# Releasing the front half of a ring slot ahead of its low parts, in a three-layer CIN kernel

## What was changed

A new semaphore `front_used` counts groups whose last native matmul (or, where a group has none, the last matmul ahead of its low ones) has been done. The product of a group now waits for it and for `zl_ready` of the group three back. The wait for `group_used` stands ahead of GpSimd's subtraction and ahead of VectorE's own, which write the low parts. The first groups, `RING` to `RING + NATIVE_GROUPS` - 1, keep the old wait ahead of the product.

```diff
--- before.py
+++ after.py
@@ -297,6 +297,7 @@
         zxl_ready = sem("zxl_ready")
         pick_banks = (zx_ps[:, 0, :], zx_ps[:, 1, :], x_ps[:], y_ps[3][:])
         z_fifth_ready = sem("z_fifth_ready")
+        front_used = sem("front_used")
         group_used = sem("group_used")
         x_ready = {layer: sem(f"x{layer}_ready") for layer in (1, 2)}
         results_ready = {layer: sem(f"results{layer}_ready") for layer in (1, 2, 3)}
@@ -584,6 +585,8 @@
                     if is_native(q):
                         continue
                     slot, (native, end, by_dve) = slot_of(i, k), parts_of(layer, g)
+                    if not isinstance(q, int) or q >= RING:
+                        pool.wait_ge(group_used, q - (RING - 1))
                     pool.wait_ge(zh_ready, q - NATIVE_GROUPS + 1)
                     nc.gpsimd.tensor_tensor(zl[:, slot, 0:end - native, :], z[:, slot, native:end, :],
                                             zh[:, slot, 0:end - native, :].bitcast(F32), ALU.subtract
@@ -665,7 +668,11 @@
                         dve.wait_ge(b_loaded, (c - HALVED + 1) * (16 * B_DMAS))
                     factor = a_ps[:, half, :]
                     dve.wait_ge(a_in_psum[layer][half], c + 1)
-                if not isinstance(q, int) or q >= RING:
+                if not isinstance(q, int) or q >= RING + NATIVE_GROUPS:
+
+                    dve.wait_ge(zl_ready, q - (RING - 1) - NATIVE_GROUPS)
+                    dve.wait_ge(front_used, q - (RING - 1) - NATIVE_GROUPS)
+                elif q >= RING:
                     dve.wait_ge(group_used, q - (RING - 1))
 
                 if is_native(q):
@@ -702,6 +709,8 @@
 
                 pos, layer, g, q, e = step
                 slot, (native, end, by_dve) = slot_of(i, k), parts_of(layer, g)
+                if not isinstance(q, int) or q >= RING:
+                    dve.wait_ge(group_used, q - (RING - 1))
                 dve.wait_ge(zxh_ready, e + 1)
                 nc.vector.tensor_tensor(dve_part("low", pos, slot, end - native), zx_ps[:, ZX_BANK[pos], :],
                                         dve_part("high", pos, slot, end - native).bitcast(F32), ALU.subtract
@@ -843,13 +852,14 @@
                     if by_dve:
                         pe.wait_ge(zxh_ready, e + 1)
                         for weights in (wh, wl):
-                            nc.tensor.matmul(y, weights[layer][:, x_weights, :], dve_part("high", pos, slot, x_part),
-                                             start=False, stop=False)
+                            mm = nc.tensor.matmul(y, weights[layer][:, x_weights, :], dve_part("high", pos, slot, x_part),
+                                 start=False, stop=False)
                     if layer == 1:
                         pe.wait_ge(z_front_ready, c + NATIVE_GROUPS)
                     for t in range(native):
-                        nc.tensor.matmul(y, w_raw[layer][:, natives.index((g, t)), :], z[:, slot, t, :],
-                                         start=False, stop=False)
+                        mm = nc.tensor.matmul(y, w_raw[layer][:, natives.index((g, t)), :], z[:, slot, t, :],
+                                              start=False, stop=False)
+                    mm.then_inc(front_used, 1)
                     last = g == GROUPS[layer] - 1
                     pe.wait_ge(zl_ready, q - NATIVE_GROUPS + 1)
                     for t, w in places:
```

## The computation

```python
def _cin(x0, conv_params, split_flags):
    B, _, D = x0.shape
    x = x0
    results = []
    for (W, b), split in zip(conv_params, split_flags):
        h = x.shape[1]
        z = jnp.einsum('bhd,bmd->bhmd', x, x0).reshape(B, h * x0.shape[1], D)
        xk = jax.nn.relu(jnp.einsum('oc,bcd->bod', W, z) + b[None, :, None])
        if split:
            half = xk.shape[1] // 2
            x, xk = (xk[:, :half], xk[:, half:])
        else:
            x = xk
        results.append(xk)
    return jnp.sum(jnp.concatenate(results, axis=1), axis=2)
...
pooled = _cin(sparse_embed, [(W1, b1), (W2, b2), (W3, b3)], [True, True, False])
return pooled @ Wo.T + bo
```

## The kernel as it stood

| | |
|---|---|
| median of three runs | 480.1 us |
| the profiled execution, its time and its span | 480.12 us, 478.3 us |
| TensorE (PE) busy | 458.2 us, 96% |
| VectorE (DVE) busy | 438.5 us, 92% |
| GpSimd (POOL) busy | 406.6 us, 85% |
| ScalarE (ACT) busy | 338.1 us, 71% |
| granted TensorE clock, mean | 0.986 of full speed |
| 16 DMA engines, mean rate | 157 GB/s |

### Profiler output for the unedited kernel

The page is one execution under the profiler, slowest core; times in us unless marked ns, Lnnn a source line. Parts: engine busy times, 40 slices in busy tenths (PEclk is TensorE's granted clock), DMA queues, the critical chain, the costliest instruction groups (busy, mean ns, idle before and its releaser), DMA issues.

```text
span 478.3 us, 6074 instructions
## 1 busy us (share of the span) xinstructions
PE 458.2 (96%) x1652; PEld 307.0 (64%) x1652; DVE 438.5 (92%) x428; ACT 338.1 (71%) x437; POOL 406.6 (85%) x148
## 2 busy tenths in 40 slices
PE   6996789999999999999999999999999999999997
PEld 2353566666766767666666667667666767666674
DVE  0589888999999999999999999999999999998997
ACT  3465976876958587785858687685868768586772
POOL 0143798998989899898989989898999989898995
PEclk8798999999999999999999999999999999999999
DMA  8896497999996949597794959699594953821100
GB/s 206 217 252 136 107 225 161 210 206 192 203 194 152 220 106 223 118 211 153 167 225 105 226 110 223 127 192 203 131 224 107 233 109 77 176 46 43 36 8 2
DMA packets 22272, 74.89 MB, mean 157 GB/s; under 512 B 5715, under 2 KB 5715, under 8 KB 18036
## 3 DMA queue, kind: packets, MB, share of 16 engines
q1 hardware_dynamic: 22260, 74.74, 71.6%
HBM read 59.51 MB, written 0.00 MB: 124 GB/s over the span
## 4 chain that ended last, share of the span: by engine, by line
POOL 42%; issue 24%; DVE 15%; PE 6%; ACT 5%; DMA 4%; SPq 3%; POOLq 0%; DVEq 0%
POOL zl L588 42%; DVE z L637 9%; DMA shifted<-xt_dram 4%; ACT zh L502 3%; DVE zx_ps L637 2%; PE y_ps L857 1%; SPq L368 1%; PE y_ps L815 1%; DVE pooled L604 1%; PE y_ps L851 1%; SPq L337 1%; ACT a_ps L436 1%; DVE zl_fourth L706 1%; DVE a_rep L622 1%; DVE w_low L599 1%
## 5 line engine op out<-in xcount | busy, mean ns | idle before, releaser
L588 POOL TENSOR_TENSOR zl<-z,zh 128x1024 fp32r<-128x1024 f32 (+1 forms) x141 | 404.0, 2902 | 54.4 <-ACT zh L502 54.3
L502 ACT ACTIVATE zh<-z 128x1024 fp32r<-128x1024 f32 (+1 forms) x141 | 176.4, 1251 | 114.9 <-DVE z L637 113.7
L637 DVE TENSOR_TENSOR z<-a_ps,b_fac 128x1536 f32<-128x1536 f32 (+2 forms) x130 | 241.9, 1862 | 14.9 <-ACT a_ps L436 5.9
L857 PE MATMUL y_ps<-zl,w_high 128*128 128x512 f32 x330 | 138.0, 511 | 6.8 <-POOL zl L588 5.4
L838 PE MATMUL y_ps<-zh,w_high 128*128 128x512 f32 x330 | 130.8, 396 | 5.5 <-ACT zh L502 5.2
L840 PE MATMUL y_ps<-zh,w_low 128*128 128x512 f32 x330 | 129.4, 392 | 0.0
L857 PEld LDWEIGHTS y_ps<-zl,w_high 128*128 128x128 f32 x330 | 57.7, 188 | 76.3 <-POOL zl L588 43.6
L851 PE MATMUL y_ps<-z,w_raw 128*128 128x512 f32 x188 | 95.8, 591 | 0.0
L838 PEld LDWEIGHTS y_ps<-zh,w_high 128*128 128x128 f32 x330 | 62.0, 188 | 21.5 <-issue 5.1
L840 PEld LDWEIGHTS y_ps<-zh,w_low 128*128 128x128 f32 x330 | 62.2, 188 | 13.9 <-issue 0.2
L637 DVE TENSOR_TENSOR zx_ps<-a_ps,b_fac 128x512 f32<-128x512 f32 x95 | 65.5, 689 | 0.0
(11 more groups left out here) (62 smaller groups left out, 291.9 us busy)
## 6 DMA issues: line engine op xcount, KB each, us to landing
b_fac<-xt_dram SPq DMA_DIRECT2D x52, 512.0 KB, 8.7
shifted<-xt_dram SPq DMA_DIRECT2D x64, 256.0 KB, 5.0
a_rep<-x_sb SPq DMA_DIRECT2D x87, 128.0 KB, 2.4
shifted<-xt_dram SPq DMA_DIRECT2D x64, 128.0 KB, 5.2
b_fac<-xt_dram SPq DMA_DIRECT2D x16, 256.0 KB, 10.4
a_rep<-x_sb SPq DMA_DIRECT2D x58, 64.0 KB, 2.3
w_raw<-w_dram SPq DMA_DIRECT2D x1, 640.0 KB, 8.0
w_raw<-w_dram SPq DMA_DIRECT2D x1, 576.0 KB, 3.9
```

What stands on the lines that cost most here:

```text
L502: nc.scalar.activation(zh[:, slot, 0:end - native, :], z[:, slot, native:end, :], ACT.Copy).then_inc(zh_ready, 1)
L588: nc.gpsimd.tensor_tensor(zl[:, slot, 0:end - native, :], z[:, slot, native:end, :], zh[:, slot, 0:end - native, :].bitcast(F32), ALU.subtract
L637: return nc.vector.tensor_tensor(dst, factor.unsqueeze(1).to_broadcast(list(dst.shape)), others, ALU.mult)
L857: mm = nc.tensor.matmul(y, wh[layer][:, w, :], zl[:, slot, t, :], start=False, stop=end_here)
```

## On the chip

The edit saved 1.6% of the run time.

The changed kernel takes 472.22 us (median of four runs, 471.7 to 473.54), the kernel before 480.33 us in the same comparison. The ratio is 0.9835 with a 95% interval of 0.9809 to 0.9862: 8.1 us faster. The profiled execution took 473.54 us with a span of 471.7 us.

A forecast was written before the change was run, and what follows sets the result against it. It took VectorE's 26.6 us a pass as the floor, just above TensorE's 26.5. Saving 0.7 us in each of 13 passes, 9 us, from 480.1 us gave 471 us, 80% range 467.5 to 478.

The forecast's parts named there:

- nearly all of VectorE's waits for the low matmuls would go: VectorE's product waits for the last low matmul three groups back: 9.7 us over 340 us, nearly all of each removed.
- two or three low matmuls ahead of the old one: Ahead of VectorE's product, the new wait was to be met some 0.5 to 0.7 us earlier than the old.
- the added waits are met already and cost nothing: Moved waits ahead of GpSimd's and VectorE's subtractions come later than the product and should be met already; no cost counted.
- The rival that put 0.15 us on every added wait: Added waits on GpSimd and VectorE cost 0.15 us each, VectorE 29.0 us a pass, kernel about 500 us; chance of slower 0.09.
- VectorE's 26.6 us would be the floor: In each steady pass of nine groups, VectorE's 26.6 us was to be the limit, just above TensorE's 26.5 us.
- 0.7 us in each of 13 passes: Saving counted in the steady passes: 0.7 us x 13 = 9 us, with TensorE having almost no slack left.
- two waits a pass: VectorE's only regular waits, twice a pass, at most 0.6 us each, for the last low matmul three groups back.

## Review

### Why the prediction was right, and where it was off

**The cause.** The gain comes from VectorE's product starting before TensorE has done the low matmuls of the group three back. With everything of the change left in, and only the old wait put back ahead of the product, the kernel took 482.05 us, 1.5 us more than the kernel before, measured beside it (480.56 us). With the change it took 472.22 us, 8.1 us less (beside 480.33 us). The early start is thus worth 9.6 us. By the traces it acts round a loop of four engines. Before, GpSimd made the low parts, TensorE used them, VectorE waited for that, and its product went through ScalarE back to GpSimd, which stood idle for 1.74 us in each pass. The change takes TensorE's low matmuls out of that loop. A pass of nine groups fell from 27.45 to 26.82 us. Releasing one matmul later gave 474.85 us, so the gain follows the moment of the release.

**That nearly all of VectorE's waits for the low matmuls would go: right for those waits, half right for the waiting.** The prediction counted 9.7 us of them in the alike passes, at most 0.6 us each. After the change no wait for a low matmul is left, but 4.5 us of waiting is back under other names: 2.6 us for the native matmuls, 1.9 us without a releaser in the trace, probably the same wait. They sit at the fifth and sixth group of a pass, and the former comes in every other pass. The prediction also put the release two or three low matmuls ahead of the old one; the code has three or four of them in a group, some 0.7 or 0.9 us at 0.23 us each, which is more than any of the old waits.

**That the added waits are met already and cost nothing: wrong, by a small sum.** The kernel with all the waits, old and new, took 1.5 us more than the kernel before (ratio 1.0032, interval 1.0016 to 1.0047). It has more waits on VectorE than the changed kernel, so what the added waits of the change cost is probably less. GpSimd's share is seen in the trace: where it had been idle, its subtraction began 0.14 us after ScalarE's end instead of 0.07 us, with one further wait ahead of it. Once a pass, that makes 0.7 us over ten passes; where the rest of the 1.5 us goes stays open. The Trainium skill, "Advanced Engine Details and Errata", under Miscellaneous Facts, gives 50 to 100 ns for a sequencer's reading of a semaphore. The 0.07 us here fits that, though no run here separates the reading from the rest. Where GpSimd was busy, nothing was lost: nine subtractions in a row took 25.7 us with one wait each and with two. The rival that put 0.15 us on every added wait and the time at 500 us was right that the waits cost something, and more than tenfold too high.

**That VectorE's 26.6 us would be the floor, just above TensorE's 26.5: wrong in order.** TensorE needs some 26.6 us (its passes never took less than 26.6 us, and each group but the two without native matmuls stays at 2.91 us or more). With 0.4 us a pass taken off VectorE the time did not fall, 472.94 us, as the product behind the shortened reduction then waited for TensorE. But TensorE isn't alone the limit either: with some 0.4 us a pass taken off it the kernel took 470.7 us, 0.12 us a pass less, and the rest came back as waits for GpSimd. The pass of 26.82 us is 0.2 us above TensorE's own need. As no engine's work alone accounts for that, it is put down here to the coupling through the ring, a faster engine at one place waiting at the next; no run shows it by itself.

**The sum.** Predicted were 0.7 us in each of 13 passes, 9 us and 471 us; measured 8.1 us and 472.2 us. A pass gave 0.63 us. Two terms that the sum had at next to nothing take from it: the waiting that came back behind the native matmuls, and the added waits. In the changed kernel, too, GpSimd starts 0.14 us after ScalarE's end, once a pass, and these 0.07 us are as much as a pass fell short by. But no run took them away by themselves, so how the shortfall is shared stays open. The count of passes is partly luck. In the two traced executions ten passes gained 6.3 us, the pass before them gained nothing, and the spans differ by 6.6 us. There the changed kernel had begun its first subtraction 0.9 us late; the kernel with all the waits, old and new, began it 0.2 us earlier than the kernel before, so the added waits are not what delays it. That 13 x 0.63 = 8.2 us meets the difference of the medians, 8.1 us, is not confirmed by these traces.

**What the prediction didn't see.** It named two waits a pass and took them for the place of the gain. With the early release at those two groups alone the kernel took 478.26 us, 2.3 us of the gain: VectorE came earlier and ran into the same wait, 0.46 us at the fifth group and 0.21 us at the seventh. With it at the seven others alone it took 481.39 us, no gain at all. All nine together give 8.1 us. The effects don't add up. The reading that fits is that a pass is as long as its slowest loop, and each group that keeps the old wait can close one.

### What to carry to other kernels

When a ring slot holds data that is read in stages, release what is read early by its own count; the worth of it is read from the producer's waits, if the engines behind it idle for want of it. Do it for every group of the ring and not only for those that show the wait, which otherwise moves on to the next. In this kernel a satisfied wait was free on GpSimd while it had work queued, and cost some 0.07 us where it was idle, so put moved waits where the engine is busy. Expect little more once the busiest engine is within a per cent of its own need.

### What wasn't expected of the hardware

The passes of the changed kernel don't settle to one length but alternate between 27.00 and 26.63 us, over ten passes in a row, with VectorE's wait of 0.38 us for the native matmuls in the longer ones:

```profile
275.52 2.29 DVE L640 TENSOR_TENSOR z<-a_ps,b_fac 128x2048 f32<-128x2048 f32 x1 [0.38 <-PE y_ps L860]
```

What makes them alternate was not tried. With the release one matmul later they still differ, by under 0.1 us, and with less work on TensorE they alternate more strongly, 26.47 and 26.92 us. A single pass is thus no measure of such a kernel; two or eight are.
